# A two-pass expert layer around attention: the first dispatch with ranks ahead of the shared expert

### What is the reference?

```python
x = x + 0.5 * ffn(layernorm(x))
x = x + attention(layernorm(x))      # 16 heads of 8, phi(t) = silu(t) + 1, linear attention per 256 tokens
x = x + 0.5 * ffn(layernorm(x))

def ffn(x):                          # 8 routed experts and a shared one, inner size 256
    shared = (silu(x @ shared_gate.T) * (x @ shared_up.T)) @ shared_down.T
    probs = sigmoid(x @ router_w.T + routing_bias)
    scores, indices = top_k(probs, 2)
    scores = scores / sum(scores)
    ...                              # w[t, e]: the score of expert e for token t, else 0
    g = silu(einsum('th,ehi->tei', x, gate_w)); u = einsum('th,ehi->tei', x, up_w)
    return shared + einsum('tei,eih,te->th', g * u, down_w, w)
```

### What was edited?

In the first dispatch TensorE does a batch's ranks before the first half of gate and up, then the next batch's routers between and after the halves. VectorE does all routing steps and the row tails before the products of the shared expert. ScalarE normalises the second tile of the next batch at the start of the turn and does its routing silu between the halves. Norm groups get smaller (seven in place of six), the constants are divided, with the paddings and their memsets later, the first slot table is made one batch later, and the expert weights' loads no longer stand behind the padding's store. The load of a tile's picked rows is put in the list when the pair buffer is expected to be free. In the attention turns ScalarE normalises one turn earlier.

```diff
-    calls = [[(FFN, 0, t) for t in ts] for ts in ((0,), (1,), (2, 3), (4, 5, 6, 7), (8, 9, 10, 11), (12, 13, 14, 15))]
+    calls = [[(FFN, 0, t) for t in ts] for ts in ((0,), (1,), (2, 3), (4, 5), (6, 7, 8, 9), (10, 11, 12, 13), (14, 15))]
...
+        def pick_places(f):
+            loads, adds = [], []
+            for t in range(tiles):
+                loads.append(max(last_slot(f, t) + LEAVE, adds[t - Y_RING] + LEAVE - 2 if t >= Y_RING else 0))
+                adds.append(max(loads[t], adds[t - 1] + 2 if t else 0))
+            return loads, adds
...
-            return last_slot(f, t) + LEAVE + 2 * (t - BATCHES[f][BATCH_OF[f][t]][0])
+            return places[f][1][t]
...
# SyncE: the loads of w_raw stand ahead of the wait for pad_ready
...
                 for s in range(FIRST_SLOTS, slots):
                     load_rows(f, s)
                     for t in loads:
-                        if last_slot(f, t) + LEAVE == s:
+                        if load_place(f, t) == s:
                             load_picks(f, t)
...
# ScalarE, dispatch
-                normalise_batch(f, 1)
+                normalise_tile(f, 1)
                 for b, ts in enumerate(BATCHES[f]):
...
-                    for c in range(HALVES):
-                        silu(f * tiles + ts[0], c)
+                    for t in ahead[1:]:
+                        normalise_tile(f, t)
+                    silu(f * tiles + ts[0], 0)
                     route_silu(f, b)
-                    if len(ahead) > 1:
-                        high((FFN, f, ahead[1]))
-                    if len(ts) > 1:
+                    for t in ahead[1:]:
+                        high((FFN, f, t))
+                    silu(f * tiles + ts[0], 1)
+                    for t in ts[1:]:
                         for c in range(HALVES):
-                            silu(f * tiles + ts[1], c)
+                            silu(f * tiles + t, c)
...
                     if b + 2 < len(BATCHES[f]):
-                        normalise_batch(f, b + 2)
+                        normalise_tile(f, BATCHES[f][b + 2][0])
...
# ScalarE, attention turns
-                    if 1 < i + 3 < tiles:
-                        normalise(i + 3)
+                    if 1 < i + 4 < tiles:
+                        normalise(i + 4)
...
# TensorE, dispatch
                     if ahead:
                         transpose_x((FFN, f, ahead[0]))
-                    gate_up_tile(f, ts[0])
+                    if b == 0:
+                        gate_up(n, 0, ts[0] % XT_RING)
+                    ranks(f, b)
+                    if b > 0:
+                        gate_up(n, 0, ts[0] % XT_RING)
+                    if ahead:
+                        router(f, ahead[0])
+                    for t in ahead[1:]:
+                        transpose_x((FFN, f, t))
+                    gate_up(n, 1, ts[0] % XT_RING)
+                    for t in ahead[1:]:
+                        router(f, t)
                     if b > 0:
                         down_shared(f, ts[0] - 1)
-                    ranks(f, b)
-                    if ahead:
-                        router(f, ahead[0])
-                    if len(ahead) > 1:
-                        transpose_x((FFN, f, ahead[1]))
-                    if len(ts) > 1:
-                        gate_up_tile(f, ts[1])
-                        down_shared(f, ts[0])
-                    if len(ahead) > 1:
-                        router(f, ahead[1])
+                    for t in ts[1:]:
+                        gate_up_tile(f, t)
+                        down_shared(f, t - 1)
...
# VectorE, dispatch
                     route(f, b, 0, MASK_STEP)
                     if ahead:
                         low((FFN, f, ahead[0]))
-                    multiply_tile(f, ts[0])
                     route(f, b, MASK_STEP, ROUTE_STEPS)
                     row_tails(f, b)
-                    if ts[0] == COUNTED:
-                        slot_table(f, 0, FIRST_STEPS)
...
+                    if b == 0:
+                        normaliser(NORM_OF[(FFN, f, 2)][0], 0, NORM_STEPS)
+                    for t in ahead[1:]:
+                        low((FFN, f, t))
+                    if 0 < b < len(BATCHES[f]) - 2 and NORM_OF[(FFN, f, BATCHES[f][b + 2][0])][1] == 0:
                         norm(NORM_OF[(FFN, f, BATCHES[f][b + 2][0])][0])
+                    multiply_tile(f, ts[0])
                     if b > 0:
                         add_shared(f, ts[0] - 1)
-                    if len(ts) > 1:
-                        multiply_tile(f, ts[1])
-                        add_shared(f, ts[0])
+                    for t in ts[1:]:
+                        multiply_tile(f, t)
+                        add_shared(f, t - 1)
+                    if ts[0] == COUNTED:
+                        paddings()
+                    if ts[0] == COUNTED + 2:
+                        slot_table(f, 0, FIRST_STEPS)
...
# VectorE, start: norm(0) comes first; constants() has the router's low part and the counting,
# paddings() the memsets of nobody_pad, pad, passed and cell_value
```

More of the change, by code:

```diff
@@ L352, in last_slot, with load_place @@
             return min(bound + FIRST_SLOTS, full * COUNTED + ROUTED - 2) if last_tile < COUNTED else bound
+        def pick_places(f):
[4 more added lines that the diff above has]
+            return loads, adds
+        places = [pick_places(f) for f in range(2)]
+        def load_place(f, t):
+            return places[f][0][t]
         def first_add(f, t):
-            return last_slot(f, t) + LEAVE + 2 * (t - BATCHES[f][BATCH_OF[f][t]][0])
+            return places[f][1][t]
         def tables_count(f, s):
@@ L383, in _ @@
             sp.dma_start(bo_rows[:], bo.partition_broadcast(2)).then_inc(attn_loaded, 16)
+            for e in range(1, EXPERTS):
+                wait_count(sp, split_lo, 0 if e == 1 else split_expert(e - 2))
+                sp.dma_start(w_raw[e % 2][:], w_experts[e, :, 0:2 * INNER]).then_inc(w_loaded[e % 2], 16)
             sp.wait_ge(pad_ready, 1)
@@ L386, in _ @@
                          nobody_pad.rearrange("p b j d -> p b (j d)")).then_inc(nobody_region, 16)
-            for e in range(1, EXPERTS):
-                wait_count(sp, split_lo, 0 if e == 1 else split_expert(e - 2))
-                sp.dma_start(w_raw[e % 2][:], w_experts[e, :, 0:2 * INNER]).then_inc(w_loaded[e % 2], 16)
             def load_tables(f, first, last):
@@ L434, in _ @@
                     sp.wait_ge(sent[ring_of(f, t)], sent_count(f, t))
-                loads = [t for t in range(tiles) if last_slot(f, t) + LEAVE < slots]
+                loads = [t for t in range(tiles) if load_place(f, t) < slots]
                 stores = [t for t in range(tiles) if first_add(f, t) + LEAVE - 3 < slots] if f else []
@@ L578, in route_silu, with normalise_tile @@
                 act.activation(score_silu[:, :, 0:n], score_safe[:, :, 0:n], ACT.Silu).then_inc(score_silu_done, 1)
[L580 to L583, removed]
+            def normalise_tile(f, t):
+                send_normalised(f, t)
+                send_second(f, t)
             def dispatch():
                 f = 0
-                normalise_batch(f, 0)
+                normalise_tile(f, 0)
                 high((FFN, f, 0))
                 split_high(0)
-                normalise_batch(f, 1)
+                normalise_tile(f, 1)
                 for b, ts in enumerate(BATCHES[f]):
@@ L803, in dispatch @@
                     ahead = BATCHES[f][b + 1] if b + 1 < len(BATCHES[f]) else ()
+                    n = f * tiles + ts[0]
                     if ahead:
                         transpose_x((FFN, f, ahead[0]))
-                    gate_up_tile(f, ts[0])
+                    if b == 0:
[10 more added lines that the diff above has]
+                        router(f, t)
                     if b > 0:
                         down_shared(f, ts[0] - 1)
-                    ranks(f, b)
-                    if ahead:
-                        router(f, ahead[0])
-                    if len(ahead) > 1:
-                        transpose_x((FFN, f, ahead[1]))
-                    if len(ts) > 1:
-                        gate_up_tile(f, ts[1])
-                        down_shared(f, ts[0])
-                    if len(ahead) > 1:
-                        router(f, ahead[1])
+                    for t in ts[1:]:
+                        gate_up_tile(f, t)
+                        down_shared(f, t - 1)
             def slot_transpose(f, s):
@@ L1257, in dispatch @@
                 f = 0
-                norm(0)
+                constants()
                 norm(1)
@@ L1261, in dispatch @@
                 split_low(0)
+                norm_stats((FFN, f, 2))
+                norm_stats((FFN, f, 3))
                 for b, ts in enumerate(BATCHES[f]):
@@ L1266, in dispatch @@
                         low((FFN, f, ahead[0]))
-                    multiply_tile(f, ts[0])
                     route(f, b, MASK_STEP, ROUTE_STEPS)
```

(40 more changed lines are left out.)

### Where does the old version spend its time?

One profiled execution on the slowest core, in us unless ns is written; L12 is line 12 of the kernel. 1 busy time (PEld: TensorE's weight loads), 2 busy tenths in 40 slices (PEclk: granted clock), 3 DMA queues, 4 the chain that ended last, 5 costly groups with the idle time before them and its releaser, 6 DMA issues.

```text
span 1031.0 us, 17934 instructions
## 1 busy us (share of the span) xinstructions
PE 756.9 (73%) x5197; PEld 691.3 (67%) x5197; DVE 579.8 (56%) x1850; ACT 487.5 (47%) x898; POOL 547.0 (53%) x576
## 2 busy tenths in 40 slices
PE   3675757555878678787688989898578886887872
PEld 2563646535878678687577878786468776776762
DVE  7755645433444465556578777776644444455552
ACT  4532333113555455455665666653235553555551
POOL 1556455655556355555325666655725554565654
PEclk9686868776999899998988998988879998999997
DMA  9111111221224334333201111112113244444443
GB/s 288 52 59 43 60 39 36 71 78 52 81 75 121 97 117 121 114 120 104 66 12 40 40 37 40 40 35 66 62 45 89 74 116 122 145 142 137 142 118 110
DMA packets 61994, 87.85 MB, mean 85 GB/s; under 512 B 13194, under 2 KB 43788, under 8 KB 61900
## 3 DMA queue, kind: packets, MB, share of 16 engines
q1 hardware_dynamic: 44620, 51.02, 17.2%
q0 software_dynamic: 17280, 35.69, 10.3%
HBM read 43.75 MB, written 42.91 MB: 84 GB/s over the span
## 4 chain that ended last, share of the span: by engine, by line
PE 47%; DVE 17%; issue 16%; another core or an unknown queue 11%; ACT 6%; DMA 1%; POOL 1%; ACTq 0%; POOLq 0%; SPq 0%; DVEq 0%
PE y_bank L852 10%; PE g_bank L722 5%; PE u_bank L724 4%; PE g_bank L724 4%; PE y_bank L787 4%; PE u_bank L722 4%; PE g_bank L723 4%; PE u_bank L723 4%; PE tr_bank L825 2%; PE tr_bank L736 2%; PE route_bank L825 2%; DVE h L1051 1%; DVE xT_lo L1302 1%; DVE h L1311 1%
## 5 line engine op out<-in xcount | busy, mean ns | idle before, releaser
L515 POOL DMA_INDIRECT y_rows<-send,y_to x284 | 277.9, 979 | 248.7 <-DVE send L1323 156.1
L503 POOL DMA_INDIRECT x_rows<-send,send_to x256 | 248.9, 972 | 203.6 <-DVE number_weight L1145 92.6
L1311 DVE TENSOR_TENSOR h<-silu_g,u_bank 128x512 f32<-128x512 f32 x142 | 97.5, 687 | 182.8 <-ACT silu_g L637 76.5
L852 PE MATMUL y_bank<-w_dn,h 128*128 x1136 | 162.8, 290 | 41.3 <-DVE h L1311 38.5
L852 PEld LDWEIGHTS y_bank<-w_dn,h 128*128 128x128 f32 x1136 | 149.1, 204 | 46.8 <-issue 46.8
L621 ACT ACTIVATE slot_gu<-w_gu 128x1024 fp32r x142 | 150.3, 1058 | 32.7 <-issue 31.3
L722 PE MATMUL g_bank<-xT_hi,slot_gu 128*128 128x256 f32 x284 | 96.4, 339 | 62.0 <-DVE xT_lo L1302 42.9
L722 PEld LDWEIGHTS g_bank<-xT_hi,slot_gu 128*128 128x128 f32 x284 | 57.6, 203 | 72.9 <-DVE xT_lo L1302 51.6
L637 ACT ACTIVATE silu_g<-g_bank 128x512 f32<-128x512 f32 x142 | 82.9, 584 | 35.0 <-remote 18.5
L787 PEld LDWEIGHTS y_bank<-w_dn,h 128*128 128x128 f32 x512 | 72.9, 220 | 35.4 <-issue 32.3
L787 PE MATMUL y_bank<-w_dn,h 128*128 128x128 f32 x512 | 73.7, 304 | 29.0 <-DVE x L1056 20.0
(11 more groups left out here) (208 smaller groups left out, 1693.4 us busy)
## 6 DMA issues: line engine op xcount, KB each, us to landing
send<-x_rows SPq DMA_DIRECT2D x142, 130.0 KB
y_pair<-y_rows SPq DMA_DIRECT2D x32, 512.0 KB
y_rows<-send,y_to POOLq DMA_INDIRECT x284
x<-x_in SPq DMA_DIRECT2D x16, 256.0 KB, 7.2
x_rows<-send,send_to POOLq DMA_INDIRECT x256
out<-x SPq DMA_DIRECT2D x16, 256.0 KB
w_raw<-w_experts SPq DMA_DIRECT2D x9, 256.0 KB
x_rows<-pad SPq DMA_DIRECT2D x16, 130.0 KB
```

The costliest lines, as they stand in the source:

```text
L503: pool.indirect_dma_start(x_rows, bass.IndirectOffsetOnAxis(ap=send_to[b % SEND_TO_RING][:, w, k:k + 1], axis=0), send[ring_of(f, t)][:, w ...
L515: pool.indirect_dma_start(y_rows, bass.IndirectOffsetOnAxis(ap=y_to[k][:, j:j + 1], axis=0), y_out[f][k][:, j, :], None).then_inc(y_sent[k ...
L852: last = pe.matmul(y_bank[par][:, j * P:(j + 1) * P], h[par][0][:, c * ROWS + j * P:c * ROWS + (j + 1) * P], w_dn[:, bass.ds(e, 1), c, :]. ...
L1311: dve.tensor_tensor(h[par][0][:], silu_g[par][:], u_bank[par][:], ALU.mult).then_inc(slot_h_done, 1)
```

### How long did it take before?

| | |
|---|---|
| median time, three runs | 1027.92 us |
| profiled execution: time, span | 1032.71 us, 1031.0 us |
| busy: TensorE, VectorE, ScalarE, GpSimd | 756.9, 579.8, 487.5, 547.0 us |
| all 256 scatters of both dispatches (L503, GpSimd) | 248.9 us busy, 972 ns each |
| first and last scatter of the first dispatch start | 24.88 us, 242.87 us |
| two memsets that move (L1375, L1376, VectorE) | 1.57 us, 1.79 us |

### What was expected?

The loop of VectorE, ScalarE and TensorE was taken to set the first dispatch's pace, one batch per some 28 us. Savings of 25 + 2 + 5 = 32 us off 1027.9 gave 996 us, between 974 and 1014.

### Did it help?

Run time went up by 1.7%.

The changed kernel is slower: 1048.66 us (median of ten runs, 1042.55 to 1067.54) against 1027.84 us (ten runs) of the kernel before, a ratio of 1.0174 [1.0133, 1.0215].

A forecast was written before the change was run, and what follows sets the result against it.

The forecast's parts named there:

- the waits of GpSimd between batches: First dispatch: 56.4 us in eight waits for routing's last operation; 3.5 us from each of seven two-tile batches, 25 us, saved.
- idle time that ended by "issue": First dispatch, TensorE: part of the wait for routing, while its rank matmuls stood still; a reorder doesn't remove it.
- The forecast's strongest way to be slower: First dispatch, TensorE stalls before ranks hold gate and up back: each two-tile batch loses 1.5 us, 1038 us; slower overall 0.05.
- The start: Start of the kernel: paddings leave it; two large memsets were 3.4 us, of which perhaps 2 us count.
- The later stages: Behind the first dispatch: moved loads of picked rows and normalising one turn earlier save 5 us of 15.
- TensorE's waits of 7.7 us for rows and 7.4 us for normalised tiles: Later stages: waits for picked rows and before the attention transposes, some of each to be saved; 5 us counted together.

### Why was the prediction wrong?

996 us was forecast, 32 us faster; the kernel is 1.7% slower by ratio (median 1048.66 us).

**The main cause.** While GpSimd's sixteen scatters of a batch run, some 20 us, signals from TensorE to the other engines come late once some microseconds have passed, many of them only when the scatters are through. The new order does all routing before the shared expert, so the scatters of a batch start earlier in the turn, and the end of the turn, up to the add of the shared expert's result for the batch's first tile, falls into that stretch. VectorE must make that add before it begins the next batch's routing. It waited 74.6 us for such adds after the change, in ten waits of which six, 52.6 us, ended 1.2 to 2.6 us after a batch's last scatter; before, all its waits for adds came to 18.7 us. The hold itself isn't new: before, VectorE's idle time without a named cause lay mostly at later steps, the routing step that needs the ranks (20.4 us) and the shared expert's products (20.0 us). New is that after the release the whole next routing was still to come: 16.2 us to the next scatter in a batch read in detail (4.6 us of them the paddings, once), where in one of the kernel before 6.6 us were left. A two-tile batch took 33.8 us in place of 27.5, and the last scatter came 35.3 us later. With that one add behind the next routing, and nothing else undone, the last scatter was back from 278.2 to 248.3 us and the kernel at 0.998 [0.993, 1.003] of the time before. With TensorE, ScalarE and VectorE in the old order and all else changed, the last scatter was at 243.4 us and the ratio 0.993 [0.986, 0.999].

**The step that failed.** The forecast read the waits of GpSimd between batches, 56.4 us, as slack that an earlier routing takes back, 3.5 us from each of seven batches. Each batch lost 6.3 us. A shorter way from mask to scatter doesn't help when the next mask hangs on an add, and the add on a signal that mostly comes only behind the scatters: what counts is how much of the loop still lies behind that signal. The change took work from in front of the scatters and put it behind them.

**What was seen and misread.** The forecast noticed idle time that ended by "issue" (the engine waited for nothing that the profile shows) and treated it as a fixed loss that a reorder leaves alone. The waits that end without a named cause aren't fixed: with every scatter of the first dispatch made twice, those of the adds grew from 74.6 to 148.2 us, one of them from 7.18 to 27.41 us, and a batch from 33.8 to 52 us. The trace of the kernel before had the sign: VectorE's three unnamed waits for the ranks ended 2.5 to 2.8 us after a batch's last scatter.

**The other side.** The forecast's strongest way to be slower was ranks that hold back gate and up on TensorE, 1.5 us per batch, 1038 us. Its sign came true, its mechanism didn't: with the first half of gate and up ahead of the ranks again the kernel stayed slow, at 1.027 [1.015, 1.039], and TensorE stood at the ranks just as long (77.8 us against 81.4 us), because the mask was late.

**The small terms.** The start was right in sign: 2 us were forecast for moving the paddings, and the first scatter came 3.3 us earlier. That it was the paddings isn't shown: with them moved and the old order kept the first scatter came 1.1 us earlier, and in another run with the dispatch of the kernel before it came 1.7 us later. The later stages were right in kind and about half again as large as forecast: 5 us were counted, and the kernel before with only the loads of picked rows and the earlier normalising changed ran at 0.9925 [0.988, 0.997], some 8 us faster. TensorE's waits of 7.7 us for rows and 7.4 us for normalised tiles, which the forecast had named, no longer stand among its waits in those stages. The norm groups, divided constants and moved paddings, with the old order, add nothing that can be measured: 0.9927 with them, 0.9925 without.

**Left open.** By what the scatters hold TensorE's signals back wasn't found. Loading of instructions doesn't explain it. The DMA queues of the kernel after from 50 to 80 us, a stretch in which an add waited 7.18 us until 77.84 us, are these (packets, MB, share of the 16 engines):

```profile
q0 software_dynamic: 512, 1.07, 11.0%
q14 instruction: 2, 0.02, 0.3%
```

Of instruction blocks only two small packets moved there. Around the longer wait, of 11.35 us until 111.75 us, none moved at all from 92 to 113 us, only 480 packets of the scatters. With their share at 11.0%, and at 14.1% from 92 to 113 us, the DMA engines weren't full on average, which speaks against their bandwidth. Nor did TensorE have matmuls on record from 103.4 to 122.1 us that a lower clock could have drawn out.

### What carries over to other kernels?

In a loop in which engines wait for each other in program order, ask of each operation not only what stands behind it, but what it waits for at the moment at which the new order brings it there; an operation with a late signal must not stand ahead of the one that starts the next turn. When waits end by something that the profile can't name, compare their ends with the ends of other engines' bursts before counting them as fixed or as slack. An add that nobody needs soon, such as that of the shared expert here, can go behind the next turn's critical steps: one such move took 29.9 us off the first dispatch and the kernel from 1.0174 to 0.998 of the time before, some 20 us.

### What was not expected of the hardware?

In the batch read in detail a signal of TensorE arrived 13 us after the modelled end of its matmul while GpSimd's indirect transfers ran (98.6 to 111.75 us), and two signals, of jobs 4.8 us apart by the records, let two engines go within 0.06 us. With every transfer made twice such a wait reached 27.41 us, and the signal came 33.6 us after the modelled end (89.2 to 122.85 us). The transfers are small: the sixteen of a batch moved 1.07 MB in the 30 us from 50 to 80 us.

The Trainium skill, SBUF — State Buffer, "SBUF: two separate sides", says that engine ports and DMA ports are apart, so that neither a compute operation slows a DMA nor the other way round. For the data this case has no number against it; for the signals of TensorE the run with doubled scatters shows an add that went on only 4.6 us after the last of them.
